# A transformer layer on one core: MLP matmuls on scaled 16-bit halves instead of float32r, and new orders on all engines

## The chip, the core and the metric

The kernel runs on one core of one Trainium2 chip. The core has a matmul engine (TensorE, PE in the profile, its weight loads PEld), three elementwise engines (VectorE or DVE, ScalarE or ACT, GpSimd or POOL) and a queue for transfers (SyncE, SP). The metric is the device time of one execution in microseconds, the median of several runs. Each engine works through its own queue in order; semaphores order the engines among one another.

## The reference

Sixteen sequences (`b`) of 128 tokens (`s`) with 256 features go through one decoder layer, conditioned by a vector for each sequence (8 query heads, one key and value head, 1024 inner features):

```python
def ada_rms(x, t, w, tw):
    n = x * jax.lax.rsqrt(jnp.mean(jnp.square(x), axis=-1, keepdims=True) + EPS)
    return n * (w * (1.0 + t @ tw.T))[:, None, :]

h = ada_rms(x, time_emb, ln1_w, ln1_tw)
q, k, v = h @ Wq.T, h @ Wk.T, h @ Wv.T          # then rotary angles on q and k
attn = jax.nn.softmax(q @ k / sqrt(32), axis=-1)
x = x + (attn @ v) @ Wo.T
h = ada_rms(x, time_emb, ln2_w, ln2_tw)
return x + jax.nn.silu(h @ Wg.T) * (h @ Wu.T) @ Wd.T
```

## The kernel before

**Precision by halves.** A float32 operand is cut into a high part, rounded to a narrower type, and a low part, the rest. A product is three matmuls (`three_passes`, lines 717 to 719): high times high, high times low, low times high. The projections and the MLP keep both parts in float32r; queries, keys, probabilities and values keep them in float16, brought into range by a bound that the chip works out at the start (`qkv_weight_norms`, `bound_terms`, `bound_sum`, `unscales`). Cutting takes two instructions of 128x512 or less: ScalarE or VectorE writes the high part (`weight_high`, `norm2_high`, `high_of_pair`), VectorE or GpSimd subtracts (`weight_low`, line 339, `norm2_low`, line 1186, `low_of_pair`, line 329).

**Tiling.** Token tiles are the sequences, t = 0 to 15. The attention of a tile is `project_qkv`, `turn_qk`, `scores`, four instructions of exponentials for each half of the heads, `turn_probs` (float32, line 791), `context` (float16, line 800), `turn_context` and `project_out`. The MLP takes two tiles m at a time, 256 tokens, in 24 pieces of six matmuls (`mlp_piece`): 0 to 15 are gate and up, alternating over the eight blocks of 128 inner features, 16 to 23 are down. Gate and up results lie in four PSUM banks, a pair q of blocks in two of them. `tanh_of_pair`, `silu`, `gated`, `high_of_pair` and `low_of_pair` take a pair q (0 to 3) from there into `m_hi` and `m_lo`; the down pieces wait for `m_lo`, piece 22 for that of pair 3.

**Order.** Each engine's order is written out by hand as a list of calls. TensorE: attention of tiles 0 to 2 with warm-up matmuls between (`keep_warm(n)`, n pairs of a float16 128x256 matmul on zeros), then MLP pair 0 mixed with tiles 3 to 5. The loop over g = 2 to 6 mixes the attention of tiles 2g and 2g + 1 with the last pieces of pair g - 2 and pieces 0 to 19 of pair g - 1. The tail has the rest. The queues of the other engines are lists of the same form.

**Weights.** Gate and up weights (`wgu_sb`, 2 MB in two transfers) and down weights (`wd_sb`, 1 MB) are loaded by SyncE and cut in twelve slices, `mlp_w[0]` to `[11]`, 0 to 7 of gate and up, 8 to 11 of down. VectorE takes the high part of slices 0 to 3, ScalarE of 4 to 11, GpSimd all low parts. Piece 0 waits for four low parts, piece 8 for eight, the down pieces for one more each.

## Time and profile before

| | us |
|---|---|
| median of 3 runs (lowest, highest) | 245.83 (245.38, 246.11) |
| the profiled execution | 244.84 |
| its span, first to last instruction | 243.0 |
| TensorE busy | 232.9 (96%) |
| VectorE busy | 178.6 (73%) |
| ScalarE busy | 172.6 (71%) |
| GpSimd busy | 116.6 (48%) |
| TensorE's granted clock, mean | 0.999 |

Busy time of TensorE counts the time in which at least one matmul is on its way; neighbours overlap, so what one costs is read from start to start. Idle time of an engine is named after what ended it. The chain that ended last gives 86% of the span to TensorE, 5% to VectorE.

### The profile page before, as it was taken

To read this page: it belongs to the slowest core of one execution; us is meant where nothing else is said; L and a number is where in the kernel's file an instruction comes from. 1 tells how busy PE (TensorE), PEld (TensorE's weight loads), DVE (VectorE), ACT (ScalarE), POOL (GpSimd) and SP (SyncE) were. 2 spreads that over 40 slices of the span, in tenths; PEclk is the share of its full clock that TensorE was granted. 3 is DMA by queue.
4 is the path that set the end of the run, shared out by engine and by line. 5 is a ranking of instruction groups with operands and counts; after the bars stand their busy time and mean duration, and the time that the engine had idled before them with its cause. 6 is when DMAs were issued, how large, how long until landed. Compare 5 with 4: busy or idle time off the path is not lost.

```text
span 243.0 us, 6394 instructions
## 1 busy us (share of the span) xinstructions
PE 232.9 (96%) x2268; PEld 219.9 (91%) x2268; DVE 178.6 (73%) x468; ACT 172.6 (71%) x471; POOL 116.6 (48%) x208
## 2 busy tenths in 40 slices
PE   7979867999999999999999999999999999999995
PEld 5867657999999999999999999999999999999995
DVE  5598967879769777779669766979667975883442
ACT  4799787799948785877767884968777873862330
POOL 0326667968732656067424654175516651343240
PEclk9999999999999999999999999999999999999999
DMA  6994342000010001000010001000010001000001
GB/s 191 291 414 163 121 150 88 3 0 4 1 46 0 3 0 46 2 4 0 3 43 3 1 4 45 3 0 3 0 47 0 3 1 46 0 3 23 23 1 43
DMA packets 6415, 11.06 MB, mean 45 GB/s; under 512 B 1136, under 2 KB 2032, under 8 KB 6256
## 3 DMA queue, kind: packets, MB, share of 16 engines
q1 hardware_dynamic: 5952, 10.32, 11.8%
q8 instruction: 18, 0.29, 0.5%
q10 hardware_dynamic: 432, 0.34, 0.5%
q14 instruction: 13, 0.11, 0.1%
HBM read 8.55 MB, written 2.10 MB: 44 GB/s over the span
## 4 chain that ended last, share of the span: by engine, by line
PE 86%; DVE 5%; ACT 2%; POOL 2%; DMA 1%; issue 1%; SPq 0%; POOLq 0%; DVEq 0%; ACTq 0%
PE mlp_ps L717 20%; PE mlp_ps L719 19%; PE mlp_ps L718 19%; PE half_ps L791 5%; PE half_ps L782 3%; PE half_ps L800 3%; PE bank_b L717 2%; PE mlp_ps L724 2%; PE bank_a L717 2%; PE bank_a L719 2%; PE bank_b L719 2%; PE bank_a L718 2%; PE bank_b L718 2%; DMA cond_sb<-in_condT_dram 1%; PE bank_a L812 1%
## 5 line engine op out<-in xcount | busy, mean ns | idle before, releaser
L717 PE MATMUL mlp_ps<-h_hi,wgu_hi 128*128 128x256 f32 x256 | 77.3, 302 | 1.0 <-POOL wgu_lo L339 1.0
L719 PE MATMUL mlp_ps<-h_hi,wgu_lo 128*128 128x256 f32 x256 | 72.0, 281 | 0.0
L718 PE MATMUL mlp_ps<-h_lo,wgu_hi 128*128 128x256 f32 x256 | 71.9, 281 | 0.0
L329 POOL TENSOR_TENSOR m_lo<-wgu_sb,m_hi 128x512 fp32r<-128x512 f32 x31 | 39.9, 1289 | 42.2 <-ACT m_hi L521 42.2
L717 PEld LDWEIGHTS mlp_ps<-h_hi,wgu_hi 128*128 128x128 f32 x256 | 48.1, 188 | 2.4 <-POOL wgu_lo L339 1.2
L718 PEld LDWEIGHTS mlp_ps<-h_lo,wgu_hi 128*128 128x128 f32 x256 | 48.6, 190 | 0.0
L719 PEld LDWEIGHTS mlp_ps<-h_hi,wgu_lo 128*128 128x128 f32 x256 | 48.1, 188 | 0.0
L476 ACT ACTIVATE probs<-half_ps,minus_max,unscale 128x128 f32<-128x128 f32 x120 | 44.4, 467 | 2.5 <-DVE minus_max L1140 2.4
L717 PE MATMUL mlp_ps<-wd_hi,m_hi 128*128 128x256 f32 x128 | 37.1, 290 | 0.0
L719 PE MATMUL mlp_ps<-wd_hi,m_lo 128*128 128x256 f32 x128 | 35.9, 280 | 0.0
L718 PE MATMUL mlp_ps<-wd_lo,m_hi 128*128 128x256 f32 x128 | 35.8, 280 | 0.0
L516 ACT ACTIVATE wgu_sb<-mlp_ps 128x512 f32<-128x512 f32 x32 | 19.1, 597 | 16.7 <-PE mlp_ps L719 15.8
L1137 DVE TENSOR_REDUCE raw_max<-half_ps 128x4 f32<-128x512 f32 x30 | 20.6, 685 | 13.5 <-PE half_ps L782 13.5
L1206 DVE SCALAR_TENSOR_TENSOR wgu_sb<-wgu_sb,mlp_ps 128x512 f32<-128x512 f32 x32 | 21.9, 683 | 9.0 <-ACT wgu_sb L516 8.4
L1145 DVE SCALAR_TENSOR_TENSOR pT_lo<-half_ps,pT_hi 128x512 f16<-128x512 f32 x30 | 20.4, 686 | 7.8 <-ACT pT_hi L483 7.8
L521 ACT ACTIVATE m_hi<-wgu_sb 128x512 fp32r<-128x512 f32 x32 | 20.2, 631 | 6.0 <-DVE wgu_sb L1213 5.8
L718 PEld LDWEIGHTS mlp_ps<-wd_lo,m_hi 128*128 128x128 f32 x128 | 24.2, 189 | 0.0
L717 PEld LDWEIGHTS mlp_ps<-wd_hi,m_hi 128*128 128x128 f32 x128 | 24.1, 188 | 0.0
L719 PEld LDWEIGHTS mlp_ps<-wd_hi,m_lo 128*128 128x128 f32 x128 | 24.1, 188 | 0.0
L1213 DVE SCALAR_TENSOR_TENSOR wgu_sb<-wgu_sb,mlp_ps 128x512 f32<-128x512 f32 x32 | 21.9, 686 | 0.9
L483 ACT ACTIVATE pT_hi<-half_ps 128x512 f16<-128x512 f32 x30 | 17.6, 611 | 1.0 <-PE half_ps L791 1.0
L323 POOL TENSOR_TENSOR var<-ms,eps 128x1 f32<-128x1 f32 x16 | 3.1, 192 | 31.7 <-ACT junk L495 31.7
(152 smaller groups left out, 545.7 us busy)
## 6 DMA issues: line engine op xcount, KB each, us to landing
wgu_sb<-in_wgu_dram SPq DMA_DIRECT2D x2, 1024.0 KB, 7.1
xT_sb<-in_xT_dram SPq DMA_DIRECT2D x7, 256.0 KB, 2.8
x_sb<-in_x_dram SPq DMA_DIRECT2D x7, 256.0 KB, 3.1
out_dram<-x_sb SPq DMA_DIRECT2D x7, 256.0 KB, 2.0
wd_sb<-in_wd_dram SPq DMA_DIRECT2D x1, 1024.0 KB, 10.0
tw_sb<-in_tw_dram SPq DMA_DIRECT2D x2, 256.0 KB, 3.6
wqkv_sb<-in_wqkv_dram ACTq DMA_DIRECT2D x1, 320.0 KB, 3.8
x_sb<-in_x_dram SPq DMA_DIRECT2D x2, 128.0 KB, 3.3
```

Of the source, the lines that this page charges most:

```text
L329: nc.gpsimd.tensor_tensor(m_lo[:, 2 * q:2 * q + 2], act_m[q % 2], m_hi[:, 2 * q:2 * q + 2].bitcast(F32), ALU.subtract).then_inc(m_lo_done, 1)
L476: e = nc.scalar.activation(probs[:, h], head_bank(t, i)[:, (h % HH) * S:(h % HH + 1) * S], ACT.Exp, bias=minus_max[:, h:h + 1], scale=unsc ...
L483: nc.scalar.activation(pT_hi[:, HH * i:HH * i + HH], head_bank(t, i).rearrange("p (h t) -> p h t", t=S), ACT.Copy, scale=P_SCALE).then_inc ...
L516: nc.scalar.activation(th, mlp_ps[:, k:k + 2, 0], ACT.Tanh, scale=0.5).then_inc(tanh_done, 1)
L521: nc.scalar.activation(m_hi[:, 2 * q:2 * q + 2], act_m[q % 2], ACT.Copy).then_inc(m_hi_done, 1)
L717: nc.tensor.matmul(out_ap, a_hi, b_hi, start=first, stop=False)
L718: nc.tensor.matmul(out_ap, a_hi, b_lo, start=False, stop=False)
L719: return nc.tensor.matmul(out_ap, a_lo, b_hi, start=False, stop=last)
L1137: nc.vector.tensor_reduce(raw_max[:, half], head_bank(t, i).rearrange("p (h t) -> p h t", t=S), AX.X, ALU.max, negate=True).then_inc(raw_m ...
L1145: nc.vector.scalar_tensor_tensor(pT_lo[:, half], head_bank(t, i).rearrange("p (h t) -> p h t", t=S), P_SCALE, pT_hi[:, half], ALU.mult, AL ...
L1206: nc.vector.scalar_tensor_tensor(sg, th, 1.0, mlp_ps[:, k:k + 2, 0], ALU.add, ALU.mult).then_inc(gate_done, 1)
L1213: nc.vector.scalar_tensor_tensor(act_m[q % 2], sg, 0.5, mlp_ps[:, k:k + 2, 1], ALU.mult, ALU.mult).then_inc(m_done, 1)
```

## The change

The MLP's operands become float16 in high and low part: all twelve weight slices, the normalised input `h2`, and the gated products `m`. To bring them into range, the weights and the input's conditioning vector are multiplied by scales from bounds that the chip works out. For these, TensorE multiplies each 128x128 block of the MLP weights by itself, reading the upper 16 bits of each float32 number as bfloat16 (`gram`, 32 blocks of gate and up, 16 of down, sums on the diagonal). VectorE takes the diagonals and their maxima (`gram_tops`, `ada_top`), TensorE turns and spreads them over the partitions (`turn_tops`, `spread_tops`), VectorE makes squared inverse scales (`inv_squares`) and GpSimd roots (`mlp_scales`, `mlp_invs`). VectorE then multiplies each weight slice in place (`weight_scale`, twelve of 128x512), and the high part of a slice waits for that. The scales are taken out again in instructions that are there already: tanh takes one as its factor, `gated` a constant, `finish` multiplies by `y_scale`. `ada_scaled` and `mlp_unscales` make these factors. Number, shape and operands of the MLP's matmuls stay as they are. The order of all four engines' queues is new in many places; `keep_warm` pairs go from 36 to 29.

```diff
+H_TOP = 2.0**-22
+W_TOP = 1.03 * 2.0**-30
+M_SCALE = 2.0**-46
+Y_SCALE = 2.0**45
...
-        wgu_sb, wgu_hi, wgu_lo = sb("wgu_sb", [P, C, 2, INTER]), sb("wgu_hi", [P, C, 2, INTER], F32R), sb("wgu_lo", [P, C, 2, INTER], F32R)
-        wd_sb, wd_hi, wd_lo = sb("wd_sb", [P, J, HID]), sb("wd_hi", [P, J, HID], F32R), sb("wd_lo", [P, J, HID], F32R)
+        wgu_sb, wgu_hi, wgu_lo = sb("wgu_sb", [P, C, 2, INTER]), sb("wgu_hi", [P, C, 2, INTER], F16), sb("wgu_lo", [P, C, 2, INTER], F16)
+        wd_sb, wd_hi, wd_lo = sb("wd_sb", [P, J, HID]), sb("wd_hi", [P, J, HID], F16), sb("wd_lo", [P, J, HID], F16)
...
-        h2_hi, h2_lo = sb("h2_hi", [P, B, C, S], F32R), sb("h2_lo", [P, B, C, S], F32R)
+        h2_hi, h2_lo = sb("h2_hi", [P, B, C, S], F16), sb("h2_lo", [P, B, C, S], F16)
...
-        m_hi, m_lo = sb("m_hi", [P, J, TOK], F32R), sb("m_lo", [P, J, TOK], F32R)
+        m_hi, m_lo = sb("m_hi", [P, J, TOK], F16), sb("m_lo", [P, J, TOK], F16)
...
+            def mlp_scales():
+                pool.wait_ge(inv_sq_done, 2)
+                nc.gpsimd.tensor_tensor(mlp_scale[:], inv_sq[:], minus_half[:].broadcast_to([P, 3]), ALU.pow).then_inc(mlp_scale_done, 1)
...
             rstd1_of(1, 1)
             qk_low(0)
-            qk_low(1)
             v_unscales()
             split_v(0)
+            qk_low(1)
             rstd1_of(2, 0)
-            weight_low(range(0, 1))
             split_v(1)
-            weight_low(range(1, 2))
-            weight_low(range(2, 3))
-            rope_sum(2)
             o_weight_low()
             rstd1_of(3, 1)
+            mlp_scales()
+            mlp_invs()
+            weight_low(range(0, 1))
+            split_v(2)
+            rope_sum(2)
+            weight_low(range(1, 2))
             qk_low(2)
+            weight_low(range(2, 3))
             rstd2_of(0, 0)
             rstd2_of(1, 1)
-            split_v(2)
             weight_low(range(3, 4))
+            rope_sum(3)
             rstd1_of(4, 0)
             weight_low(range(4, 5))
-            rope_sum(3)
+            qk_low(3)
             weight_low(range(5, 6))
-            qk_low(3)
             weight_low(range(6, 7))
             weight_low(range(7, 8))
...
                 low_of_pair(g - 1, 0)
+                low_of_pair(g - 1, 1)
                 split_v(2 * g + 2)
-                low_of_pair(g - 1, 1)
+                rstd1_of(2 * g + 3, 1)
                 low_of_pair(g - 1, 2)
-                rstd1_of(2 * g + 3, 1)
                 rstd2_of(2 * g + 1, 1)
+                rope_sum(2 * g + 3)
                 low_of_pair(g - 1, 3)
-                rope_sum(2 * g + 3)
...
-                    act.wait_ge(*((ld_wgu[i // 4], 16) if i < len(halves) else (ld_wd, 16)))
+                    act.wait_ge(w_scaled, i + 1)
...
+            def gram(n):
+
+                pe.wait_ge(q_ready, 1)
+                if n == 0:
+                    pe.wait_ge(ld_wgu[0], 16)
+                    pe.wait_ge(ld_wgu[1], 16)
+                    blocks = [wgu_sb[:, c, which, j * P:(j + 1) * P] for c in range(C) for which in range(2) for j in range(J)]
+                else:
+                    pe.wait_ge(ld_wd, 16)
+                    blocks = [wd_sb[:, j, c * P:(c + 1) * P] for j in range(J) for c in range(C)]
+                for i, w in enumerate(blocks):
+                    top = w.bitcast(BF16)[:, 1::2]
+                    mm = nc.tensor.matmul(bank_b[:, n * P:(n + 1) * P], top, top, start=(i == 0), stop=(i == len(blocks) - 1))
+                mm.then_inc(gram_mm, 1)
+
+            def turn_tops():
+
+                pe.wait_ge(tops_done, 2)
+                pe.wait_ge(ld_ident, 16)
+                nc.tensor.transpose(bank_b[0:3, 2 * P:3 * P], tops[:], ident_sb[:]).then_inc(tops_turned, 1)
+
+            def spread_tops():
+
+                pe.wait_ge(row_spread, 1)
+                nc.tensor.matmul(bank_b[:, 3 * P:3 * P + 3], ones[0:3], top_diag[:], start=True, stop=True).then_inc(tops_spread, 1)
...
-            keep_warm(3)
+            keep_warm(5)
             turn_qk(0)
             keep_warm(4)
             scores(0)
             turn_qk(1)
+            gram(0)
+            gram(1)
+            turn_probs(0, 0)
+            scores(1)
+            turn_tops()
             project_qkv(2, 0)
-            scores(1)
             keep_warm(2)
-            turn_probs(0, 0)
-            keep_warm(4)
+            spread_tops()
             turn_probs(0, 1)
-            keep_warm(7)
+            keep_warm(9)
...
+            def weight_scale(i):
+                wide = mlp_w[i][0]
+                dve.wait_ge(*((ld_wgu[i // 4], 16) if i < len(halves) else (ld_wd, 16)))
+                dve.wait_ge(mlp_scale_done, 1)
+                dve.wait_ge(gram_mm, 2)
+                n = 1 if i < len(halves) else 2
+                nc.vector.tensor_scalar(wide, wide, mlp_scale[:, n:n + 1], None, ALU.mult).then_inc(w_scaled, 1)
...
+            def gram_tops():
+
+                dve.wait_ge(gram_mm, 2)
+                dve.wait_ge(ld_ident, 16)
+                nc.vector.tensor_tensor(gram_diag[:], bank_b[:, 0:2 * P].rearrange("p (n m) -> p n m", n=2),
+                                        ident_sb[:].unsqueeze(1).broadcast_to([P, 2, P]), ALU.mult).then_inc(diag_done, 1)
+                dve.wait_ge(diag_done, 1)
+                nc.vector.tensor_reduce(tops[:, 1:3], gram_diag[:], AX.X, ALU.max).then_inc(tops_done, 1)
...
+            def inv_squares():
+
+                dve.wait_ge(tops_spread, 1)
+                nc.vector.tensor_scalar(inv_sq[:, 0:1], bank_b[:, 3 * P:3 * P + 1], H_TOP, BOUND_MIN, ALU.mult, ALU.add).then_inc(inv_sq_done, 1)
+                nc.vector.tensor_scalar(inv_sq[:, 1:3], bank_b[:, 3 * P + 1:3 * P + 3], W_TOP, BOUND_MIN, ALU.mult, ALU.add).then_inc(inv_sq_done, 1)
...
+                nc.vector.scalar_tensor_tensor(x_sb[:, pick(t)], mlp_ps[:, s, 0].unsqueeze(1), y_scale[:], x_sb[:, pick(t)], ALU.mult,
+                                               ALU.add).then_inc(y_done, 1)
...
+            ada_top()
+            row_max(0, 1)
+            gram_tops()
             norm1_low(3, 1)
-            row_max(0, 1)
             row_max(1, 0)
+            top_rows()
+            p_low(0, 0)
+            inv_squares()
+            rope(2, 0)
+            weight_scale(0)
+            weight_high(W_VECTOR[0:1])
+            p_low(0, 1)
             row_max(1, 1)
-            weight_high(W_VECTOR[1:2])
-            rope(2, 0)
-            p_low(0, 0)
-            p_low(0, 1)
-            weight_high(W_VECTOR[2:3])
             context_sums(0, 0)
             context_sums(0, 1)
             normalise(0, 0)
             normalise(0, 1)
+            weight_scale(1)
+            weight_scale(2)
+            weight_high(W_VECTOR[1:2])
+            weight_scale(3)
             p_low(1, 0)
+            c_low(0)
             p_low(1, 1)
             context_sums(1, 0)
-            c_low(0)
+            residual(0)
+            weight_high(W_VECTOR[2:3])
+            ada_scaled()
             context_sums(1, 1)
             normalise(1, 0)
             normalise(1, 1)
-            residual(0)
-            weight_high(W_VECTOR[3:4])
+            weight_scale(4)
             c_low(1)
-            residual(1)
+            weight_scale(5)
             norm2(0, 0)
             norm1_low(4, 0)
+            residual(1)
+            weight_scale(6)
+            weight_high(W_VECTOR[3:4])
+            weight_scale(7)
+            mlp_unscales()
+            norm2_low(0)
             row_max(2, 0)
+            row_max(2, 1)
             norm2(1, 1)
-            norm2_low(0)
-            row_max(2, 1)
+            rope(3, 1)
+            weight_scale(8)
             norm2_low(1)
```

## Rows read from the trace of the kernel before

**Rows 1.** The page: busy tenths of TensorE in 40 slices.
```profile
PE   7979867999999999999999999999999999999995
```
**Rows 2.** Table of stretches: length, busy us (instructions) by engine, clock, DMA share, GB/s.
```profile
17.00:39.56 22.56, 17.67 (x186) 13.95 (x187) 18.93 (x50) 19.76 (x59) 15.68 (x30) 1.00 0.45 162
39.56:65.00 25.44, 25.34 (x256) 24.36 (x257) 20.19 (x51) 22.21 (x61) 20.44 (x28) 1.00 0.01 2
65.00:198.30 133.30, 133.30 (x1343) 128.81 (x1341) 103.39 (x271) 100.91 (x281) 64.16 (x121) 1.00 0.03 12
```
**Rows 3.** Groups by line and shape: busy us, mean ns, idle before.
```profile
L717 PE MATMUL mlp_ps<-h_hi,wgu_hi 128*128 128x256 f32 x256 | 77.3, 302 | 1.0 <-POOL wgu_lo L339 1.0
```
**Rows 4.** Timeline of TensorE, pair 6 to pair 7: start, duration, instruction.
```profile
221.79 0.28 PE L719 MATMUL mlp_ps<-wd_hi,m_lo 128*128 128x256 f32 x1
...
222.85 0.28 PE L719 MATMUL mlp_ps<-wd_hi,m_lo 128*128 128x256 f32 x1
...
223.34 0.28 PE L719 MATMUL mlp_ps<-h_hi,wgu_lo 128*128 128x256 f32 x1
...
233.42 0.28 PE L719 MATMUL mlp_ps<-h_hi,wgu_lo 128*128 128x256 f32 x1
```
**Rows 5.** Timeline, warm-up matmuls and what follows.
```profile
37.08 1.04 PE L724 MATMUL mlp_ps<-warm 128*128 128x256 f16 x8
37.95 0.60 PE L791 MATMUL half_ps<-ident_sb,probs 128*128 128x128 f32 x4
```
**Rows 6.** Turning of queries and its follower (timeline); weight loads (groups by shape).
```profile
121.48 0.39 PE L765 MATMUL bank_b<-ident,q_hl 128*128 128x128 f16 x4
121.70 0.19 PE L800 MATMUL half_ps<-v_parts,pT_hi 128*128 128x65 f16 x1
...
L717 PEld LDWEIGHTS mlp_ps<-h_hi,wgu_hi 128*128 128x128 f32 x256 | 48.1, 188 | 2.4 <-POOL wgu_lo L339 1.2
...
L765 PEld LDWEIGHTS bank_b<-ident,q_hl 128*128 128x128 f16 x60 | 3.9, 98 | 0.5 <-DVE x_sb L1175 0.5
```
**Rows 7.** Timeline of TensorE at two changes of type.
```profile
120.56 0.37 PE L717 MATMUL mlp_ps<-h_hi,wgu_hi 128*128 128x256 f32 x1
120.76 0.28 PE L718 MATMUL mlp_ps<-h_lo,wgu_hi 128*128 128x256 f32 x1
...
20.08 0.66 PE L791 MATMUL half_ps<-ident_sb,probs 128*128 128x128 f32 x4
20.58 1.04 PE L724 MATMUL mlp_ps<-warm 128*128 128x256 f16 x8
```
**Rows 8.** Timeline about the second tile's turning; down weights in the list of transfers.
```profile
17.73 0.39 PE L717 MATMUL bank_a<-wqkv_hi,h_hi 128*128 128x320 f32 x1
...
18.79 0.62 PE L782 MATMUL mlp_ps<-k_st,q_st 64*128 64x128 f16 x16
...
9.24 0.68 SPq L256 DMA_DIRECT2D wd_sb<-in_wd_dram  x1
...
wd_sb<-in_wd_dram SPq DMA_DIRECT2D x1, 1024.0 KB, 10.0
```
**Rows 9.** Groups by line and shape: a cast on VectorE.
```profile
L1195 DVE CAST wgu_hi<-wgu_sb 128x512 fp32r<-128x512 f32 x4 | 1.7, 419 | 0.0
```
**Rows 10.** Line 1181 with min/median/max ns, and the timeline at 35 us.
```profile
L1181 DVE TENSOR_SCALAR x2n<-x_sb,rstd x16: 343/353/1431, 32.7 to 219.4; 128x256 f32<-128x256 f32 x16
...
35.31 1.43 DVE L1181 TENSOR_SCALAR x2n<-x_sb,rstd 128x256 f32<-128x256 f32 x1
35.33 1.27 POOL L339 TENSOR_TENSOR wgu_lo<-wgu_sb,wgu_hi 128x512 fp32r<-128x512 f32 x1
```
**Rows 11.** Timeline of the last pair's chain in one turn of the loop.
```profile
143.37 0.65 ACT L521 ACTIVATE m_hi<-wgu_sb 128x512 fp32r<-128x512 f32 x1
144.10 1.28 POOL L329 TENSOR_TENSOR m_lo<-wgu_sb,m_hi 128x512 fp32r<-128x512 f32 x1 [2.00 <-ACT m_hi L521]
146.27 0.28 PE L717 MATMUL mlp_ps<-wd_hi,m_hi 128*128 128x256 f32 x1
```

More of the change, by code:

```diff
@@ L515, in tanh_of_pair @@
                 k = 2 * (q % 2)
-                nc.scalar.activation(th, mlp_ps[:, k:k + 2, 0], ACT.Tanh, scale=0.5).then_inc(tanh_done, 1)
+                if isinstance(m, int) and m == 0 and q == 0:
+                    act.wait_ge(gate_scale_done, 1)
+                nc.scalar.activation(th, mlp_ps[:, k:k + 2, 0], ACT.Tanh, scale=gate_scale[:]).then_inc(tanh_done, 1)
             def high_of_pair(m, q):
@@ L820, in project_out @@
                     wait(pe, q_ready, 1)
+                    wait(pe, inv_sq_done, 2)
                     wait(pe, x2_done, t)
@@ L1367, in _ @@
             gated(0, 2)
+            c_low(3)
             row_max(4, 0)
-            norm1_low(5, 1)
-            c_low(3)
-            row_max(4, 1)
             residual(3)
@@ L1374, in _ @@
             gated(0, 3)
+            row_max(4, 1)
             norm2(3, 1)
@@ L1430, in _ @@
             residual(14)
+            p_low(15, 0)
             silu(6, 1)
             gated(6, 1)
[L1433 removed]
+            norm2(14, 0)
             p_low(15, 1)
[L1435 removed]
             context_sums(15, 0)
```

302 lines of the change are left out of this document (166 added, 136 removed).

## The prediction, made before the changed kernel ran

> **What bounds the kernel now.** I read the page's 40 slices first. After slice 7 TensorE is busy in nine tenths or more of each slice but the last [rows 1]. The table of stretches then gives three stages [rows 2]. Until 39.56 us, where the first MLP piece starts, TensorE is busy for 17.67 of the last 22.56 us, much of it with warm-up matmuls, while VectorE has 18.93 and ScalarE 19.76: this stage belongs to the chains of the elementwise engines. From 39.56 to 65.00 TensorE has 25.34 of 25.44. From 65.00 to 198.30 lie the five turns of the loop over pairs of batches, 26.67 us each, and TensorE is busy for every microsecond; VectorE has 103.39 of 133.30 (78%), ScalarE 76%, GpSimd 48%. The tail is the same work without the next pair's attention. So before 39.56 us a microsecond taken from TensorE is worth nothing, and behind it nearly all counts.
>
> The profiled execution took 244.84 us with a span of 243.0, so 1.84 us lie around the span; the median of the runs shown is 245.83, that is 0.99 above it. I make the sum on the span and carry it over with 1.84 and 0.99.
>
> **Part 1: the MLP's matmuls.** The listing by shape counts 256 for the first of three passes with gate and up weights [rows 3], so 768 in all, and half as many, 384, with down weights. Its mean of 302 ns is no cost, since neighbours overlap; I take start to start. In the last pair, from 223.34 to 233.42 us, 84 matmuls of the first kind start, 0.120 us each; from 221.79 to 222.85 there are 9 of the second, 0.118 us [rows 4]. What would a 16-bit one of 256 columns cost? The warm-up matmul has this shape and type: 8 from 37.08 to 37.95 us are 0.109 each, the time up to the next operation's start included [rows 5]. These reload one unchanging stationary tile. That distinct tiles don't hold a 16-bit stream up is borne out by the turning of queries, whose stationary tiles differ and which takes 4 matmuls of 128 columns in 0.22 us, and by weight loads of 98 ns against 188 for float32r [rows 6]. I take 0.109: 768 x 0.011 + 384 x 0.009 = 8.4 + 3.5 = 11.9 us. If the 0.01 us lay in the change of tile and not in the type, it is nothing. The other end goes by columns: 256 at the 0.055 per 128 of the query rows are 0.110, so no more than this is to be had.
>
> **Part 2: changes of type.** Behind 16-bit work the first float32r matmul costs more: 120.56 to 120.76 us is 0.20 where 0.12 is usual [rows 7]. Five or six of the MLP's entries in a turn stand behind context, score or turning matmuls and would lose these 0.08; three entries into the float32r projections gain them. That is 0.2 us a turn in favour. Against it, behind the float32 turning of probabilities a 16-bit matmul starts 0.50 after the first of the four (20.08 to 20.58) [rows 7], which may be some hundredths more than a float32r one needs; with five places a turn I allow 0.3. I enter zero, with 0.3 a turn to either side.
>
> **Part 3: the bounds.** They need all MLP weights. The down weights are issued at 9.24 us and land 10.0 later, at 19.2 to 19.9 [rows 8]. TensorE is done with turning the second queries at 17.73, where the projection of batch 2 starts [rows 8]; the 48 products of weights with themselves stand there, ahead of the first turning of probabilities and the second scores. At 0.055 us, the spacing of 16-bit turnings of 128 columns (4 in 0.22) [rows 6], they take 2.7 us; at float32r's price per column plus weight load, about 0.11, 5.2. I take 2.7, since both operands are 16-bit: from 17.9 they run into the landing and end near 20.7. Turning the first probabilities, now at 20.08 [rows 7], slips by 0.6, and the second scores, now at 18.79 [rows 8], by 2.4. The Trainium skill (TensorE: Matmul & The Clock Gate, Back-to-back issue gap) has about 81 ns a matmul for a real stream of loads and matmuls of 128 columns; by that the products would be 3.9 us long, an estimate, and end 1.2 later. The row with distinct stationary tiles speaks for the lower price.
>
> Behind this come diagonal, maxima, a transposition, a spreading matmul, squares and a power on GpSimd. I walked the new queues of all engines, each instruction with the duration that the same instruction has in the trace: the products end 20.7; VectorE's diagonal and maximum, for which I take two casts' time [rows 9], 21.6; row_max(1, 0), now behind scores that end 22.0, 23.0; top_rows 23.5; inv_squares, queued behind the first p_low, 24.4; mlp_scales 25.1. VectorE waits for the products about 1.1 us in gram_tops, and everything of the attention queued behind it waits too.
>
> **Part 4: VectorE ahead of the first piece.** Nine of the twelve weight_scale instructions (128x512, from and to SBUF) stand ahead of it. The cast of the same size takes 0.42, starting the next at 0.34 or so [rows 9]: 3.1 us. With ada_top 0.35, gram_tops 0.8, top_rows 0.4, inv_squares 0.3, ada_scaled 0.2 and mlp_unscales 0.5 that is 5.6 us more. VectorE has 3.6 idle us between 17.00 and 39.56 [rows 2], and these are waits in chains, which don't all vanish. In my walk p_low(0, 1) ends 1.8 us later than now, normalise(0) 2.4, normalise(1) 4.5; then waits for projections are filled with scales, and the second norm2_low ends at 42.9 instead of 39.5: piece 0 starts 3.4 us later.
>
> One cost isn't in the walk. At 35.31 us TENSOR_SCALAR on x2n took 1.43 us instead of its median of 0.353, and ended just behind GpSimd's subtraction, which ran 35.33 to 36.60 [rows 10]. The scales are of the same kind, and GpSimd runs 1.27 us long weight_low instructions among them. Bounds: nothing, as no cast was caught (0.42 each [rows 9]), or each of nine scales delayed by 1.27 - 0.42 = 0.85, 7.7 us. In my walk two overlap a weight_low for most of its length, one with a wait later; I take 1.0. The Trainium skill (SBUF, Who interferes with whom) says that VectorE's two-port instructions and GpSimd hold a port pair for a whole instruction and block each other. By that rule the nine scales, with GpSimd busy some 70% of that stretch, would lose about half of the upper bound, 4 us as an estimate; the trace agrees in the row of x2n, and its four casts, which met no subtraction, say nothing on it. Together: first piece at 39.56 + 4.4 = 44.0.
>
> **Part 5: 39.56 to 65.00.** 120 matmuls save 1.3 us, three more scales add 1.0 to VectorE (20.19 of 25.44) beside GpSimd's 20.44 and ScalarE's 22.21 [rows 2]. I count a gain of zero, bounds +1.3 and -1.0.
>
> **Part 6: the loop.** 480 gate and up and 240 down matmuls: 480 x 0.011 + 240 x 0.009 = 7.4 us, a turn of 25.2 instead of 26.67. VectorE would be at 82%. What is late next? The chain of the last pair of gated products: ScalarE's high half at 143.37, GpSimd's low half from 144.10 to 145.39, and its reader, piece 22, at 146.27 [rows 11]: 0.9 us in hand. In that stretch TensorE gets faster by 42 x 0.01 = 0.4, and rope_sum is put ahead of the low half on GpSimd, where 2.0 us were idle [rows 11]. Elementwise instructions keep their shapes, and I take their durations as they are. So it holds, barely; I charge 0.2 us a turn, 1.0, bounds 0 and 3.
>
> **Part 7: the tail.** 192 and 120 matmuls: 3.2 us, less 0.3 for the last pair's chain, whose final low half is waited for today.
>
> **Sum.** +4.4 + 0 - 7.4 + 1.0 - 2.9 = -4.9. The span is 238.1, the execution 239.9, the median 240.9. I round down to 240.5, as the warm-up pairs (29 instead of 36) leave TensorE freer in front.
>
> **The rivals.**
> (A) The full gain: the queues made anew take up the bounds' work, piece 0 starts only 2 us late, and the loop runs at 25.0. Sum: +2 - 1.3 - 8.4 - 3.2 = -10.9, 235.0 us. For it: 3.6 idle us on VectorE ahead of piece 0, and the gain on a saturated TensorE. Against: my walk leaves only 2 of these usable. Chance 0.17.
> (B) The loop gives half back: VectorE or ScalarE chains bind, turns take 26.0. Sum: +4.4 - 3.4 - 2.9 = -1.9, 244.0. Speaking for it, the 0.9 us in hand; against, VectorE and ScalarE idle a fifth of the loop. A front in which half the scales meet a subtraction (3.9 us instead of 1.0) comes out alike, at -4.9 + 2.9 = -2.0, and is counted here: the row of x2n speaks for it. It is what the Trainium skill's rule of part 4 gives. Chance 0.13 for both.
> (C) Slower: the front binds. Every scale meets a weight_low (7.7 instead of 1.0) and the products cost 5.2 instead of 2.7. Piece 0 then starts at 39.56 + 3.4 + 7.7 + 2.5 = 53.2, and the sum is +13.6 - 7.4 + 1.0 - 2.9 = +4.3: 250. The point from which it decides is piece 0 at 39.56 + 9.3 + 0.7, about 49.6. The row of x2n speaks for it; that eight of nine scales could start while GpSimd is between subtractions, which in the walk stand 2 to 4 us apart, against. Chance 0.07.
> (D) 16-bit matmuls of the MLP keep 0.119 us: the change of stationary tile sets it. Sum +4.4 to +5, 250.5. The query rows speak against [rows 6]. Chance 0.04.
> My forecast, 240.5, has 0.59, with its own range 237 to 243.
>
> **Range and chances.** From 235.0, where A lies, to 245.5, which takes in B; beyond are C, D and the outer part of A. A measurement here tells 0.3% from no change, 0.74 us: faster is below 245.1, same up to 246.6. Faster: forecast 0.59, A 0.17 and most of B, 0.84; same 0.05; slower 0.11, C and D.
>
> **What the next profile would show.** Start to start of 0.109 in the last pair's pieces (part 1 and D); 48 products in 2.7 us from about 17.9 (part 3); first piece near 44 (parts 3, 4, C); weight_scale at 0.42 or stretched to 1.3 beside GpSimd's subtractions (part 4); turns of 25.2 to 25.4 us with TensorE idle 0.2 in each (part 6, B). I would be wrong in sign if piece 0 came after 49.6, or if TensorE's idle time in the loop passed 1.5 us a turn.

## The result, and the profile after

The changed kernel takes 244.41 us in the median of 20 runs (241.78 to 246.27) beside 245.87 (244.88 to 247.03) for the kernel before: a ratio of 0.9914, 95% interval 0.9887 to 0.9941. The ratio leaves out three of the twenty runs, which count as slow because they lie over 1.5% above the quickest. I had forecast 240.5. The profiled execution took 241.78 us with a span of 240.0 and was the quickest of the twenty. So the span fell by 3.0 us and the median by only 1.5. Two gaps have to be explained, the one inside the trace and the one between it and the median.

The page of the kernel after: busy time by engine, then busy tenths and TensorE's clock in 40 slices.
```profile
PE 226.7 (94%) x2305; PEld 194.2 (81%) x2305; DVE 186.4 (78%) x492; ACT 172.9 (72%) x471; POOL 113.2 (47%) x210
...
PE   7999778699899999999999999999999999999995
...
PEclk9999997999999999999999999999999999999999
```
Against [rows 1], slice 8 (42 to 48 us) has a 6 and slice 11 an 8 where nines stood, and the granted clock has a 7 in slice 7.

The table of stretches of the kernel after (columns as in [rows 2]), cut at piece 0, scores(4), the loop's first scores and the last.
```profile
17.00:45.25 28.25, 21.31 (x239) 17.05 (x238) 25.98 (x78) 20.15 (x61) 15.54 (x27) 0.94 0.40 130
45.25:64.14 18.89, 17.68 (x186) 14.54 (x186) 15.12 (x39) 15.52 (x40) 15.37 (x25) 1.00 0.01 3
64.14:77.45 13.31, 13.09 (x135) 10.95 (x134) 10.37 (x28) 10.50 (x30) 7.29 (x13) 1.00 0.06 22
77.45:191.03 113.58, 113.31 (x1207) 98.81 (x1207) 94.94 (x244) 90.29 (x250) 54.30 (x107) 1.00 0.03 11
191.03:240.00 48.97, 46.04 (x457) 40.34 (x456) 29.86 (x67) 24.65 (x59) 16.55 (x26) 1.00 0.05 17
```
Piece 0 starts at 45.25 instead of 39.56: +5.69 us. The same four stages of the kernel before were 17.89, 13.73, 119.23 and 52.59 long, so behind piece 0 the differences are +1.00, -0.42, -5.65 and -3.62, together -8.69. Scores of the second tile stand at 77.45 and 191.03, 4.5 turns apart: 25.24 us a turn, where [rows 2] gives 26.67.

Timeline of TensorE in the kernel after: the front's new products, and the last pair's gate and up pieces.
```profile
18.80 2.00 PE L778 MATMUL bank_b<-wgu_sb 128*128 128x128 bf16 x32
20.64 1.08 PE L778 MATMUL bank_b<-wd_sb 128*128 128x128 bf16 x16
21.55 0.60 PE L846 MATMUL half_ps<-ident_sb,probs 128*128 128x128 f32 x4
...
222.58 0.27 PE L748 MATMUL mlp_ps<-h_hi,wgu_lo 128*128 128x256 f16 x1
...
231.75 0.27 PE L748 MATMUL mlp_ps<-h_hi,wgu_lo 128*128 128x256 f16 x1
```
84 matmuls start between the last two rows, in 9.17 us: 0.109 each, against 0.120 in [rows 4]. The 48 products of weights with themselves (the two rows of line 778) take 21.55 - 18.80 = 2.75 us, 0.057 each.

The line of the scalings in the kernel after, with min, median and max ns:
```profile
L1259 DVE TENSOR_SCALAR wgu_sb<-wgu_sb,mlp_scale x8: 473/480/609, 26.2 to 39.3; 128x512 f32<-128x512 f32 x8
L1259 DVE TENSOR_SCALAR wd_sb<-wd_sb,mlp_scale x4: 478/479/497, 44.1 to 56.7; 128x512 f32<-128x512 f32 x4
```
Its groups by line and shape, beside [rows 3] and [rows 10]:
```profile
L746 PE MATMUL mlp_ps<-h_hi,wgu_hi 128*128 128x256 f16 x256 | 69.9, 273 | 1.2 <-issue 0.6 <-DVE h_lo L1242 0.5
L1235 DVE TENSOR_SCALAR x2n<-x_sb,rstd 128x256 f32<-128x256 f32 x16 | 6.2, 390 | 0.1
```
None of the twelve scalings was stretched by more than 0.13 us; the longest, 0.61 us from 29.84, ran beside a GpSimd instruction (`rope_sum`) that ended at 30.16. Keep these rows in mind: such durations are no property of the instruction, as e11_order shows.

### The profile page after: what moved, and what is told of

It reads as the page before. It is cut to its first block, busy times and chain, and to the rows that moved or that the text cites. A ratio compares the mean times of both kernels' runs of the same rounds, so it can differ in the third digit from the quotient of the medians.

```text
span 240.0 us, 6514 instructions
## 1 busy us (share of the span) xinstructions
PE 226.7 (94%) x2305; PEld 194.2 (81%) x2305; DVE 186.4 (78%) x492; ACT 172.9 (72%) x471; POOL 113.2 (47%) x210
## 4 chain that ended last, share of the span: by engine, by line
PE 64%; ACT 8%; DVE 7%; issue 4%; POOL 1%; POOLq 0%; DVEq 0%; ACTq 0%
PE mlp_ps L746 15%; PE mlp_ps L747 14%; PE mlp_ps L748 14%; ACT probs L501 4%; PE half_ps L846 4%; PE half_ps L855 4%; PE mlp_ps L891 2%; PE half_ps L837 2%; DVE raw_max L1191 2%; DVE rope_s L1170 1%; PE bank_b L820 1%; PE bank_a L867 1%; ACT cT_hi L514 1%; PE bank_b L746 1%; PE bank_b L748 1%
## 5 line engine op out<-in xcount | busy, mean ns | idle before, releaser
L746 PE MATMUL mlp_ps<-h_hi,wgu_hi 128*128 128x256 f16 x256 | 69.9, 273 | 1.2 <-issue 0.6
L748 PE MATMUL mlp_ps<-h_hi,wgu_lo 128*128 128x256 f16 x256 | 69.8, 273 | 0.0
L747 PE MATMUL mlp_ps<-h_lo,wgu_hi 128*128 128x256 f16 x256 | 69.8, 273 | 0.0
L352 POOL TENSOR_TENSOR m_lo<-wgu_sb,m_hi 128x512 f16<-128x512 f32 x31 | 36.0, 1163 | 23.2 <-ACT m_hi L550 23.2
L746 PE MATMUL mlp_ps<-wd_hi,m_hi 128*128 128x256 f16 x128 | 35.0, 274 | 0.0
L748 PE MATMUL mlp_ps<-wd_hi,m_lo 128*128 128x256 f16 x128 | 34.9, 273 | 0.0
L747 PE MATMUL mlp_ps<-wd_lo,m_hi 128*128 128x256 f16 x128 | 34.9, 273 | 0.0
L746 PEld LDWEIGHTS mlp_ps<-h_hi,wgu_hi 128*128 128x128 f16 x256 | 25.0, 98 | 5.6 <-issue 1.3
L748 PEld LDWEIGHTS mlp_ps<-h_hi,wgu_lo 128*128 128x128 f16 x256 | 25.0, 98 | 2.9
L747 PEld LDWEIGHTS mlp_ps<-h_lo,wgu_hi 128*128 128x128 f16 x256 | 25.1, 98 | 2.3
```

Source lines behind the costliest of these rows:

```text
L352: nc.gpsimd.tensor_tensor(m_lo[:, 2 * q:2 * q + 2], act_m[q % 2], m_hi[:, 2 * q:2 * q + 2], ALU.subtract).then_inc(m_lo_done, 1)
L746: nc.tensor.matmul(out_ap, a_hi, b_hi, start=first, stop=False)
L747: nc.tensor.matmul(out_ap, a_hi, b_lo, start=False, stop=False)
L748: return nc.tensor.matmul(out_ap, a_lo, b_hi, start=False, stop=last)
```

## The experiments

**First theory: the clock.** The new front has 29 warm-up pairs for 36. Timeline of TensorE in the kernel after, at the second output projection.
```profile
35.44 0.44 PE L867 MATMUL mlp_ps<-ident_sb,ctx_n 128*128 128x128 f32 x2 [1.65 <-DVE ctx_n L1219]
36.81 0.38 PE L746 MATMUL bank_b<-wo_hi,cT_hi 128*128 128x256 f32 x1 [0.93 <-DVE cT_lo L1224]
37.03 0.28 PE L747 MATMUL bank_b<-wo_lo,cT_hi 128*128 128x256 f32 x1
...
37.54 0.41 PE L747 MATMUL bank_b<-wo_lo,cT_hi 128*128 128x256 f32 x1
37.76 0.41 PE L748 MATMUL bank_b<-wo_hi,cT_lo 128*128 128x256 f32 x1
37.97 0.44 PE L815 MATMUL bank_a<-ident,k_hl 128*128 128x128 f16 x2
...
39.52 1.06 PE L753 MATMUL mlp_ps<-warm 128*128 128x256 f16 x4
```
After waits of 1.65 and 0.93 us the projection's matmuls go from 0.12 to 0.21 apart, and two warm-up pairs take over twice their time. Stretches of the kernel after from 38 to 42 us:
```profile
38.00:40.00 2.00, 1.72 (x12) 1.27 (x12) 1.76 (x7) 1.45 (x5) 0.61 (x2) 0.50 0.69 227
40.00:42.00 2.00, 2.00 (x25) 1.45 (x23) 1.48 (x5) 1.49 (x4) 1.57 (x2) 0.85 0.00 0
```
The granted clock is 0.50 in one: 1.2 GHz of 2.4. The Trainium skill (TensorE: Matmul & The Clock Gate, What's actually happening) tells that the chip gates this engine's clock by how busy it has lately been; the trace agrees in that the waits come first and the slow matmuls behind.

**e1_warm** fills those waits (20 pairs more; its expectation counts one too few):
```diff
+            keep_warm(4)
             turn_context(0, True)
...
+            keep_warm(6)
             turn_context(1, True)
+            keep_warm(3)
             project_out(1, True)
...
-            keep_warm(2)
+            keep_warm(3)
             scores(2)
             project_qkv(3, 1)
+            keep_warm(4)
...
+            keep_warm(2)
             mlp_piece(0, 0, True)
```


> The changed kernel with 19 more warm-up pairs in TensorE's queue where it stood idle ahead of the first MLP piece (4 ahead of turn_context(0), 6 ahead of turn_context(1), 3 ahead of project_out(1), one more ahead of scores(2), 4 behind project_qkv(3, 1), 2 ahead of piece 0; one was 29, now 49 with the one). Theory 1 (clock): the executions of the changed kernel differ by 4.5 us because TensorE's granted clock falls in the sparse front, mean 0.993 in the quickest and 0.979 in most. With the gaps filled the mean clock is 0.998 or more in every execution, the spread shrinks to about 1.5 us and the median falls from 244.4 to 241.0 to 242.0. Rival: the spread comes from elsewhere and warm-up matmuls only stand in the way: the median stays at 244 to 245 and the spread over 3 us.

Measured: 241.38 us (241.14 to 242.33, 5 runs), ratio 0.9833 (0.9806 to 0.986). The same stretches in its trace:
```profile
38.00:40.00 2.00, 1.60 (x25) 1.21 (x24) 1.89 (x8) 1.83 (x7) 0.83 (x3) 1.00 0.51 180
40.00:42.00 2.00, 2.00 (x27) 1.73 (x22) 1.86 (x5) 1.64 (x6) 1.15 (x2) 1.00 0.04 8
```
The median fell by 3.0 us and the spread from 4.5 to 1.2, though piece 0 starts only 0.57 earlier (44.68). The kernel after has executions of that length as well; what the pairs take away is the long ones. Among its twenty runs the four with a mean clock of 0.993 took 241.78 to 242.65 us, the sixteen with 0.965 to 0.979 took 242.35 to 246.27. Only one of the four was profiled, so where the others lost their clock is not seen.

One part of the theory missed: I had asked for a mean clock of 0.998 or more in every execution, and two of the five had 0.985 and 0.986. The profiled one is of these, and yet the quickest. The page of e1_warm has another hole, early:
```profile
PEclk9679999999999999999999999999999999999999
```
From 8 to 14 us the granted clock is 0.50, after TensorE had been busy for 1.08 us of 6 to 8; scores(0) starts 0.55 later than in the kernel after (17.79, 17.24). So a mean clock alone does not tell what an execution lost: it matters where the hole lies.

**e10_cold** does the reverse to the kernel before: 10 of its 36 pairs go.
```diff
             context(0, 0)
-            keep_warm(1)
             context(0, 1)
-            keep_warm(1)
...
             context(1, 0)
-            keep_warm(1)
             context(1, 1)
-            keep_warm(3)
...
             turn_x2(1, 1, None)
-            keep_warm(4)
```


> The kernel before with 10 of its 36 warm-up pairs ahead of piece 0 taken out: those between the products with the values, those ahead of project_out(0), and those ahead of turn_probs(2, 0), the gaps in which the changed kernel has none or fewer. Clock theory: executions fall to half clock between 30 and 45 us as they do in the changed kernel, the median rises by 1 to 3 us to 247 to 249 us and the executions spread over more than 2.5 us. Rival (the changed kernel's lower clock has another cause, its products that bound the weights or its 16-bit weight passes, and warm-ups in these gaps matter little): 245.5 to 246.3 us with the spread of before, 2 us.

247.42 us (247.25 to 248.25, 5 runs) beside 245.83, ratio 1.0076 (1.0047 to 1.0105). Its page has the same hole, here at 37 to 49 us, and an early one at 6 to 12:
```profile
PEclk9799996799999999999999999999999999999999
```
So float32r work in the old order loses its clock too: +1.6 us, at the low end of what the theory asked. The spread of 1.0 us was not the one expected, and the three executions with a mean clock of 0.992 or 0.993 took 247.25 to 247.42 as well, so the rise can't be read off the mean clock. The rival's time (245.5 to 246.3) is out: the hole needs neither the products nor the 16-bit passes. Whether they deepen it was not tested.

**Second theory: what is the front's 5.7 us?** Type, order and added work were taken apart. **e2_types** is the kernel before with 16-bit tiles alone, unscaled, without bounds:
```diff
-        wd_sb, wd_hi, wd_lo = sb("wd_sb", [P, J, HID]), sb("wd_hi", [P, J, HID], F32R), sb("wd_lo", [P, J, HID], F32R)
+        wd_sb, wd_hi, wd_lo = sb("wd_sb", [P, J, HID]), sb("wd_hi", [P, J, HID], F16), sb("wd_lo", [P, J, HID], F16)
```
and so for wgu, h2 and m. 

> The kernel before, in its own orders, with one thing changed: high and low halves of the MLP weights, of its input and of the gated products are float16. No bounds, no scales, so the output is less exact where values are small. Theory: a 128x256 matmul starts every 0.109 us instead of 0.119 to 0.120, 1152 of them save 11.9 us, and the front is as it was, piece 0 at 39.5: 234 to 235 us, with turns of the loop of 25.2 us. Rival 1: the old orders don't let TensorE run faster, since chains such as the last pair's bind: turns of 25.7 to 26.2 and 237 to 240 us. Rival 2: the type is worth nothing: 245.5.

237.19 us (236.89 to 238.28, 6 runs), ratio 0.9661 (0.9635 to 0.9686). Piece 0 at 40.09, turns of 25.87. The type alone is worth 8.6 us; the old loop order gives some 0.6 a turn back, as the first rival had it.

**e7_newloop** adds the changed kernel's orders from the loop on (the lines of each engine's list from `for g in range(2, G - 1)`). 

> The kernel before with only the 16-bit types (as in e2_types) and, from the loop on, the changed kernel's orders of all engines; the order up to the loop is that of before, and neither the products that bound the weights nor the scalings are made. Theory 1 (the loop's gain and the front's loss are two things, both of the orders): the front stays at e2_types' 40.1 us, and each turn falls from 25.87 to 25.24 us as in the changed kernel, 5.5 turns of 0.63 = 3.5 us: 237.2 - 3.5 = 233.7 us (232.8 to 234.8). Theory 2 (the period of 25.24 us leans on what the new front leaves done ahead of the loop): the period stays at 25.8, 236.5 to 237.5 us.

235.00 us (234.79 to 235.28, 4 runs), ratio 0.9563 (0.9527 to 0.96). The front keeps its 40.06:
```profile
40.06 0.27 PE L717 MATMUL mlp_ps<-h_hi,wgu_hi 128*128 128x256 f16 x1 [0.89 <-POOL wgu_lo L339]
```
The turn is 25.2 us as in the changed kernel, so the period needs nothing of the new front; the gain is 2.2 us for the 3.5 expected.

**e3_nobounds**, **e4_noscale** and **e9_bare** take e1_warm and leave out the bounds' steps (constants in their place), the twelve scalings, and both:
```diff
-            gram(0)
-            gram(1)
...
-            turn_tops()
...
-            weight_scale(0)
...
```


> The first of these kernels (changed kernel with filled gaps) without the bounds of weights and conditioning vector: no products of weights with themselves, no diagonals, maxima, transposition and spreading; the inverse squares are constants set at the start, so that the scales don't follow the data. The twelve weight_scale instructions, roots and factors stay. What it leaves out is the making of the bounds. Theory A (the chain through TensorE costs at the front: scores(1) waits behind the 48 products, VectorE waits in gram_tops): piece 0 comes 2.0 to 3.0 us earlier than with the bounds, and the time is 2 to 3 us lower. Theory B (only VectorE's instruction time counts, 1.9 us of it, much of it in gaps): 0.5 to 1.5 us lower.

> The first of these kernels (changed kernel with filled gaps) without the twelve weight_scale instructions on VectorE; high parts wait for the loads alone, a constant keeps the products in range. It leaves out the multiplication of the weights by their scales, so the output isn't the layer's. The bounds are still made. Theory A (VectorE is the bound of the front, nine scales of 0.48 us, started every 0.40, stand ahead of piece 0): piece 0 is 3 to 4 us earlier, and with the three others spared the time is 3.5 to 4.5 us lower. Theory B (the dependency chain from the products on is the bound, and scales fill VectorE's gaps): under 1.5 us.

> e1_warm with both kinds of added work left out: no products that bound the weights, no tops and no inverse squares (constants stand in their place), and none of the twelve scalings of weight slices. What is left in front is the new order alone. Theory 1 (the order costs the front's time): piece 0 still starts at 44 to 45.5 us and the whole takes 240.0 to 241.4 us. Theory 2 (bounds and scalings hide each other, and only together they cost): piece 0 at 40 to 41.5 us, 236.5 to 238 us.

Medians: 241.92 (241.31 to 242.33, 4 runs), 240.62 (240.52 to 243.55, 5 runs) and 241.54 (239.74 to 242.73, 3 of 4 runs; the fourth took 243.74), against e1_warm's 241.38. Piece 0 of e9_bare:
```profile
43.37 0.27 PE L746 MATMUL mlp_ps<-h_hi,wgu_hi 128*128 128x256 f16 x1 [0.30 <-issue]
```
With neither bounds nor scalings the new order starts piece 0 at 43.4, 3.3 us behind the old one (e7_newloop, 40.06), and its span is 4.7 longer (237.9 and 233.2). Both profiles have a clock of 1.00, but the order is not all that differs: e9_bare has 49 pairs for 36, and it still makes the roots and factors, which in the kernel after take 2.0 us on GpSimd and 0.7 on VectorE. By the medians, taking work out of the fixed order gives under 1 us, which is less than theory A of either step; by the quickest executions e9_bare lies 1.4 below e1_warm. The lists keep the sequence that was laid round that work. e9_bare's four executions lie 4 us apart (clocks 0.972 to 1.0), perhaps since its 49 pairs fit e1_warm's gaps and not its own. Single profiles are to be read with care here: e3_nobounds starts piece 0 at 45.82 and e4_noscale, whose profiled run was its longest, at 47.24, both later than e1_warm with more work.

One wait moved among these: ScalarE's h_hi of the second group waits for its input's DMA, landing at about 14 to 16 us. Timeline of ScalarE in e3_nobounds:
```profile
15.06 0.69 ACT L470 ACTIVATE h_hi<-xT_sb,ada 128x128 fp32r<-128x128 f32 x2 [1.28 <-DMA xT_sb<-in_xT_dram]
```
**e13_xt** puts it back behind four steps, as before:
```diff
-            norm1_high(2, 0, 1)
             qkv_out(1, 1)
             qk_high(0)
-            square1(2, 0, 1)
             k_out(0)
             q_out(0)
+            norm1_high(2, 0, 1)
+            square1(2, 0, 1)
```


> e1_warm with one step of ScalarE moved: norm1_high(2, 0, 1), which waits for the DMA of the second group's xT, stands behind qkv_out(1, 1), qk_high(0), k_out(0) and q_out(0), as in the kernel before, not ahead of them. Theory (the landing of that xT, seen between 13.8 and 15.8 us, holds up the whole front of the new order when it is late): scores(0) starts at 16.8 to 17.3 us in every profile, piece 0 at 44.5 to 45.3 us, the median as e1_warm's or 0.5 us below it, 240.8 to 241.4 us, with a spread under 1 us. Rival (the wait is hidden): nothing changes, 241.4 us; or the later h_hi costs more than the wait did, 241.8 to 242.5 us.

241.67 us (241.09 to 242.0, 4 runs): no gain. That wait is not where the time is.

**Third theory: can another order carry the work?** **e8_head** is the whole change with the old front order, the added steps put into its gaps by hand:
```diff
             scores(0)
+            gram(0, 0, 12)
             turn_qk(1)
             project_qkv(2, 0)
             scores(1)
-            keep_warm(2)
+            gram(0, 12)
             turn_probs(0, 0)
-            keep_warm(4)
+            gram(1)
             turn_probs(0, 1)
-            keep_warm(7)
+            keep_warm(6)
+            turn_tops()
```


> All of the change's arithmetic (bounds, scalings, 16-bit halves), its order from the loop on, but ahead of the loop the order of before, with the added steps put into its gaps: the 48 products in three parts where warm-ups stood, the bounds behind row_max(1, 1), the scalings where VectorE had casts or idle time, and 40 warm-up pairs. Theory 1 (the front's loss is the new order's): VectorE gets 4 us of added work ahead of piece 0 against 3.8 us of idle time there in e2_types, so piece 0 starts at 41.5 to 43 us against 44.7 in e1_warm, and the whole takes 233.7 + 1.4 to 2.9 = 235.1 to 236.6 us. Theory 2 (the added work sets the front, wherever it stands): piece 0 at 44 to 46 us, 238 to 240.5 us.

247.42 us (246.44 to 249.55, 10 runs), ratio 1.0071 (1.0046 to 1.0097): slower than the kernel before. Both theories missed: piece 0 starts at 43.88, but then TensorE is busy for only 31.41 of the 38.23 us up to the loop's first scores, a way that takes the kernel after 32.20:
```profile
43.88:82.11 38.23, 31.41 (x321) 25.40 (x322) 31.19 (x75) 28.53 (x77) 23.35 (x34) 1.00 0.03 9
```
The forecast of a front by piece 0 alone is too short; work that slips behind it is paid there.

**e11_order** uses a third order, which looked best by adding up durations and waits (TensorE's part below). 

> The whole change (bounds, all twelve scalings, 16-bit halves) with its own order from the loop on, but a third order of all engines ahead of the loop. It was looked for by moving one step at a time and adding up the mean durations and the waits of the traces; that sum gives e1_warm 239.7 us of span (measured 239.3), e9_bare 238.3 (237.9), e7_newloop 230.6 (233.2), and e8_head 242.1 (244.7). The 48 products go in three parts around scores(0) and scores(1), row_max(1, 1) and scores(1) come early as in the kernel before, the scalings of slices 4 to 8 stand behind norm2_low, and there are 46 warm-up pairs in the idle stretches ahead of piece 0. Theory 1 (the front's loss is all order; bounds and scalings fit beside it): piece 0 at 38 to 41 us, 233 to 236 us. Theory 2 (the added work itself costs the front 3 us or more in any order, as 4 us of VectorE's work must lie somewhere): piece 0 at 43 us or later, 238 us or more.


```diff
+            gram(0, 0, 12)
             scores(0)
             turn_qk(1)
-            gram(0)
+            gram(0, 12)
             gram(1)
-            turn_probs(0, 0)
             scores(1)
+            turn_probs(0, 0)
             turn_tops()
```
244.12 us (243.6 to 245.87, 10 runs), ratio 0.9942 (0.9923 to 0.9962), 8 us above the top of theory 1 and in the range of theory 2, as is piece 0 (44.78). The timelines of VectorE and GpSimd tell part of the reason:
```profile
27.81 2.48 DVE L1270 TENSOR_SCALAR wgu_sb<-wgu_sb,mlp_scale 128x512 f32<-128x512 f32 x2
35.04 1.05 DVE L1270 TENSOR_SCALAR wgu_sb<-wgu_sb,mlp_scale 128x512 f32<-128x512 f32 x1
36.68 1.51 DVE L1166 SCALAR_TENSOR_TENSOR h_lo<-xT_sb,ada,h_hi 128x128 fp32r<-128x128 f32 x2
40.53 1.12 DVE L1246 TENSOR_SCALAR x2n<-x_sb,rstd 128x256 f32<-128x256 f32 x1
...
27.80 0.80 POOL L333 TENSOR_TENSOR roped<-rope_c,rope_s 128x288 f32<-128x288 f32 x1
28.56 1.45 POOL L366 TENSOR_TENSOR wo_lo<-wo_sb,wo_hi 128x512 fp32r<-128x512 f32 x1
...
36.83 1.20 POOL L362 TENSOR_TENSOR wgu_lo<-wgu_sb,wgu_hi 128x512 f16<-128x512 f32 x1
```
Two scalings that take 0.87 alone took 2.48: the first ended 0.28 us behind GpSimd's rope_sum (28.60), the second 0.28 behind wo_lo (30.01). The h_lo pair, 0.60 alone, took 1.51 and ended 0.16 behind wgu_lo. The line's summary, against 480 ns in the kernel after:
```profile
L1270 DVE TENSOR_SCALAR wgu_sb<-wgu_sb,mlp_scale x8: 471/750/1489, 27.8 to 45.9; 128x512 f32<-128x512 f32 x8
L1270 DVE TENSOR_SCALAR wd_sb<-wd_sb,mlp_scale x4: 474/930/1380, 46.8 to 59.9; 128x512 f32<-128x512 f32 x4
```
The durations of the twelve add up to 10.2 us (means of 816 and 928 ns), where they are 5.9 in the kernel after. And the products had to wait 1.41 us for wgu's second half, which landed at 18.0. **e12_ordercold** is the same with 18 pairs fewer behind turn_context(0). 

> e11_order with 28 instead of 46 warm-up pairs: those between context(1, 0) and project_out(0), ahead of project_out(1), and from there to piece 0 are taken out. Clock theory: the granted clock falls to half between 30 and 42 us in the profiled execution or in others of the runs, the median is 1 to 3 us above e11_order, and the runs spread over more than 2 us. Rival (with this order TensorE waits too little in that stretch to lose its clock): within 0.5 us of e11_order.

244.69 us (244.32 to 245.58, 6 runs), 0.6 above: the mean clocks of all six fell to 0.965 to 0.979 (0.972 in the profiled one), but it cost less than the theory said. The intervals of the two ratios overlap, so it is unclear whether it cost anything.

**e16_nolow** tests the meeting itself: GpSimd's low halves of the MLP weights are cut to 32 columns and wo_lo is left whole. Two instructions that clear the low halves at the start are new (not shown).
```diff
-                    nc.gpsimd.tensor_tensor(lo, wide, hi, ALU.subtract).then_inc(w_lo_pool, 1)
+                    nc.gpsimd.tensor_tensor(lo[..., 0:32], wide[..., 0:32], hi[..., 0:32], ALU.subtract).then_inc(w_lo_pool, 1)
```


> e11_order with GpSimd's twelve operations for the weights' low halves cut to 32 columns each (the low halves are else zero, so this part of the computation is left out); VectorE's instructions and all orders are e11_order's. Port theory (VectorE's SBUF-to-SBUF operations wait for the GpSimd operation under way): the mean of a scaling falls from 816 and 928 ns to under 600, x2n from 662 towards 350, and the whole by 2 to 5 us, 239 to 242 us. Rival (the scalings are slow for another reason, such as their semaphores or the DMAs of that time): the means stay within 10%, 243.5 to 244.5 us.

240.32 us (240.12 to 240.67, 4 runs), ratio 0.9785 (0.9754 to 0.9817): 3.8 below e11_order with VectorE's list untouched. Its timelines:
```profile
29.81 2.48 DVE L1274 TENSOR_SCALAR wgu_sb<-wgu_sb,mlp_scale 128x512 f32<-128x512 f32 x2
36.30 0.47 DVE L1274 TENSOR_SCALAR wgu_sb<-wgu_sb,mlp_scale 128x512 f32<-128x512 f32 x1
37.03 0.47 DVE L1274 TENSOR_SCALAR wgu_sb<-wgu_sb,mlp_scale 128x512 f32<-128x512 f32 x1
38.09 0.60 DVE L1170 SCALAR_TENSOR_TENSOR h_lo<-xT_sb,ada,h_hi 128x128 fp32r<-128x128 f32 x2
...
30.55 1.45 POOL L368 TENSOR_TENSOR wo_lo<-wo_sb,wo_hi 128x512 fp32r<-128x512 f32 x1
```
The pair beside the uncut rope_sum and wo_lo still takes 2.48; the scaling and the h_lo pair that had met a cut instruction are back at 0.47 and 0.60. The mean of the wgu scalings fell only to 743 ns, mostly for that reason (I had asked under 600), that of wd to 477. The Trainium skill (SBUF, Who interferes with whom) says that VectorE in a two-port mode and GpSimd share a pair of ports, that whichever issues first has it for its whole instruction while the other is blocked, and that a VectorE instruction with two inputs in SBUF contends with a GpSimd one that reads SBUF. The rows of the scalings and of h_lo<-xT, which has two such inputs, agree with it.

The durations show the meetings; the 3.8 us are not all theirs. The cut also makes GpSimd's own low halves shorter (1.20 to 0.3 us each), and pieces wait for these. Piece 0 is no earlier (44.85), though scores(0) starts 2.0 later than in e11_order (20.84, 18.85), and from piece 0 to the loop's first scores e16_nolow needs 31.07 us for 34.50. How much each of the two gives was not told apart.

**e14_port** is the whole change in an order laid out with that rule and the landings in the sum; **e15_portbare** is the same without bounds and scalings. Where VectorE's list parts from the changed kernel's:
```diff
             row_max(0, 0)
-            ada_top()
...
             row_max(0, 1)
-            gram_tops()
-            norm1_low(3, 1)
+            rope(2, 0)
+            ada_top()
             row_max(1, 0)
-            top_rows()
+            row_max(1, 1)
             p_low(0, 0)
+            gram_tops()
+            context_sums(0, 0)
+            top_rows()
+            p_low(0, 1)
             inv_squares()
-            rope(2, 0)
-            weight_scale(0)
```


> The whole change again, its own order from the loop on, and a fourth order ahead of the loop. In e11_order's trace every VectorE operation starts within 0.1 us of the added-up durations but those that read and write only SBUF: two scalings begun at 27.81 took 2.48 us for 0.87 and ended as GpSimd's wo_lo did (28.56 + 1.45 = 30.01). This order was looked for as e11_order was, with two terms more: a scaling, x2n, minus_max or h_lo<-xT of VectorE that starts while GpSimd is at work ends only after it, and wgu's second half lands at 18.0 us, wd at 20.4 and the second group's xT at 14.9. With both terms the sum gives 242.1 us of span for e11_order (measured 241.9), 245.2 for e8_head (244.7), 240.6 for e1_warm (239.3) and 233.3 for e7_newloop (233.2); for this kernel 232.1, with piece 0 at 39.7 and 4.3 us lost to such meetings against 14.7 in e11_order. 48 warm-up pairs. Theory 1 (the added work costs little where it meets neither GpSimd nor a path): 233.5 to 236 us, piece 0 at 39.5 to 41.5. Theory 2 (any order with the added work pays 5 us or more in front): 239 us or more.

> e14_port with the added work left out: no products that bound the weights, no tops and no inverse squares (constants stand in their place), and none of the twelve scalings. The order is else e14_port's. It prices the added work in this order: Theory 1 (0 to 2 us): 232 to 235 us. Theory 2 (4 us or more): at least 4 us below e14_port, 231 us or less.

239.22 us (239.07 to 239.35, 4 runs), ratio 0.9737 (0.9712 to 0.9762), and 237.49 (236.84 to 238.51, 4 runs). It is the quickest kernel that does all of the work, 2.6% under the kernel before and some 5 us under the changed one, and it keeps its clock. But piece 0 comes at 44.64, not 39.7, so theory 1 missed again by 3 us and more, and the time lies just in theory 2's range:
```profile
44.64 0.27 PE L746 MATMUL mlp_ps<-h_hi,wgu_hi 128*128 128x256 f16 x1 [1.15 <-POOL wgu_lo L362]
```
It gains behind piece 0, where TensorE's work packs tighter: the loop's first scores come 30.25 us later, where the kernel after needs 32.20. The durations of its twelve scalings add up to 5.9 us, so they hardly met GpSimd. The difference of the two kernels prices bounds and scalings in this order at 1.7 us, which is theory 1's price and not the 5 of theory 2. e15_portbare stays 2.5 above e7_newloop, which has the old order: that part is the sequence again, with the roots and factors.

## Why the prediction was wrong

My 240.5 and the 244.41 are 3.9 apart, and the parts add up: 1.9 in the span (-4.9 forecast, -3.0 found), 1.6 because the median lies 2.6 above the profiled execution and not 0.99 above, and 0.4 that I had rounded down.

- **The rounding, and the carry-over to the median.** "As the warm-up pairs (29 instead of 36) leave TensorE freer in front": this is the step that failed most, a term with the wrong sign. In the gaps of the new order the pairs are no load, and without them the time is longer: 20 more took the median down by 3.0 us (e1_warm), 10 fewer took the old kernel up by 1.6 (e10_cold). I priced nothing by the clock in any part. That the pairs do it is shown. That they do it by the clock is seen in the profiled executions (0.50 from 38 to 40 us against 1.00); for the long executions of the kernel after it is argued from their mean clocks. And the price hangs on the order: in e12_ordercold 18 fewer cost 0.6, within the noise.
- **Parts 3 and 4, the front.** +4.4 against +5.7. The sum was near, its terms were not. The products' price held (2.7 and 2.75 us), but they started at 18.80 and not 17.9, since turning the second queries had itself moved from 17.53 to 18.58; mlp_scales ended at 26.11, not 25.1. The 1.0 for meetings with GpSimd was 0.25: the durations of the twelve scalings add up to 5.95 us, for 5.7 at 475 ns each, and no x2n took over 0.49. In its place stands what I had not asked. From piece 0 to piece 0 the profiles give 0.50 from the kernel before to e7_newloop (the type), 3.31 from there to e9_bare (the order, with roots, factors and 13 more pairs), 1.31 to e1_warm (bounds and scalings) and 0.57 to the kernel after (the missing pairs), together the 5.69. Each is from one profile, and no surer than about a microsecond. I took the new lists for a way to hide work and charged only the work.
- **Part 1** held: 0.109 for 0.120.
- **Parts 5 to 7**, -9.3 forecast behind piece 0, -8.7 found. The turn of 25.24 us lies in my 25.2 to 25.4. Part 5 was entered at zero and came out at +0.6 up to the loop's first scores: the stage up to scores(4) grew by 1.0, with TensorE waiting 1.2 of 18.89. e7_newloop needs 16.97 us for it and e9_bare, without bounds and scalings, 18.53 (43.37 to 61.90), so most of it stands with the order again.
- **Rivals.** B's number, 244.0, is the nearest, yet not for its reasons: the loop did not give half back, and the scalings lost 0.25 us to GpSimd and not 3.9. The meetings themselves are real: the same twelve scalings lost 4.5 us in e11_order's order (10.2 for 5.7), near the 4 us that I had worked out for nine of them by the rule of the Trainium skill (SBUF, Who interferes with whom). In the changed kernel's order they scarcely meet, so the price is one of the order. A's 235.0 is what type and loop order bring without front costs (e7_newloop, 235.0). C and D did not come: piece 0 stayed ahead of 49.6, and the matmuls left 0.119.

What stays open: why the new sequence is 3.3 us longer without bounds and scalings, and how much of that the roots, the factors and the pairs take. Its known differences (scores(1) behind turn_probs(0, 0), row_max(1, 1) behind the first scalings, exps(0, 1) behind norm1_high(3, 1, 1)) were not undone one by one. Nor is it known where the long executions of the kernel after lost their time, as none of them was profiled, or whether 239.2 is the least for the whole work.

## What to carry to other kernels

Warm-up matmuls that look like filler can be worth more than a part of the change (3.0 us here): when a change moves a wait, move them with it, and compare the clock row and the spread of the runs, not one profile. Price a new order apart from the work it was made for, by running it with all of that work left out and by running the work in the old order. And before placing SBUF-to-SBUF work on VectorE, look at what GpSimd runs beside it.

## What I had not expected of the hardware

A scaling of 128x512 on VectorE, 0.47 us alone, that starts beside a GpSimd instruction ends about 0.28 us behind it. So what it costs depends on how long the neighbour still runs: two took 2.48 us for 0.87 beside rope_sum and a 1.45 us wo_lo, one took 0.47 beside an instruction cut to 32 columns, and the 0.61 of the kernel after had only 0.32 us of its neighbour left. The same kernel ran in 241.8 to 246.3 us, with mean clocks of 0.993 in the three quickest runs and one more, and 0.965 to 0.979 in the rest. And a weights' transfer issued at 8.5 us was waited for until 18.07: adding a reader early in a kernel can turn a landing time into a bound.
